# Spreading the interaction edges of a CIN recommender tower, splitting two more, and using z2 early

## What was changed

From chunk 5 on four edges (1, 3, 5, 4) instead of two are split into halves; the low halves of edges 3 and 5 are made by VectorE, those of 1 and 4 by GpSimd. For chunks 6 to 9 the contractions stand at slots spread over the whole chunk before, beginning ahead of it, and GpSimd's products, one tile earlier, and the gathers are spread as well. From chunk 1 on the turn of x0 reads a copy of its own (`flat`, 39 partitions), loaded after the five arrangements, and is a transpose instead of a float32 matmul. At the start one warm pass of TensorE more is made, and another once four of chunk 0's six gathers have landed. At the end z2 of the first 29 tiles is copied by ScalarE, and the first layer's product with it stands before the sum of the last tile; the warm pass there is gone, and the bias of the second layer comes after the last sum.

```diff
@@ -33,7 +33,9 @@
...
-HALVES = [1, 4]
+HALVES = [1, 3, 5, 4]
+VECTOR_LOWS, POOL_LOWS = [3, 5], [1, 4]
 WHOLE = 5
@@ -135,13 +137,14 @@
...
 FIRST_ORDER, FIRST_AT = [0, 1, 2, 3, 4, 5, 6], [6, 10, 14, 18, 22, 26, 30]
-SPLIT_ORDER, SPLIT_AT = [0, 2, 1, 3, 4, 5, 6], [9, 11, 14, 17, 24, 27, 30]
-HIGH_AT = [9, 17]
+SPLIT_ORDER, SPLIT_AT = [0, 2, 1, 3, 5, 4, 6], [9, 11, 14, 17, 26, 28, 30]
+HIGH_AT = [9, 13, 23, 24]
+LOW_AT = [15, 24]
 PAIRS_IN = [[0, 1, 2], [3, 4], [5, 6], []]
-WARM = 10
-WARM_AT_END = 1
+WARM = 11
+NEAR = 4
@@ -149,6 +152,10 @@
...
+KNOWN_TILES = NT - 3
+KNOWN = KNOWN_TILES * TR
+KNOWN_AT = SLOT0[NT - 1] + 6
@@ -156,8 +163,15 @@
...
 def order_of(q):
-    return FIRST_ORDER if q < FIRST else SPLIT_ORDER
+    return FIRST_ORDER if q < FIRST else SPLIT_ORDER if q == FIRST else SPREAD_ORDER
...
+SPREAD_ORDER, SPREAD_AT = [0, 2, 1, 3, 5, 4, 6], [-4, 2, 8, 14, 20, 25, 29]
+SPREAD_HIGH_AT = [-3, 8, 15, 17]
+SPREAD_LOW_AT = [10, 17]
+SPREAD_PAIRS_IN = [[0, 1, 2], [3], [4, 5], [6]]
@@ -169,15 +183,22 @@
...
     else:
-        for i, some in enumerate(PAIRS_IN):
+        ahead, lists = (0, PAIRS_IN) if q + 1 == FIRST else (1, SPREAD_PAIRS_IN)
+        for i, some in enumerate(lists):
             for e in some:
-                plan("pool_multiply", TILE0[q] + i, (q + 1, e))
+                plan("pool_multiply", TILE0[q] + i - ahead, (q + 1, e))
     if q + 1 >= WHOLE:
-        for e, k in zip(HALVES, HIGH_AT):
+        for e, k in zip(HALVES, HIGH_AT if q + 1 == FIRST else SPREAD_HIGH_AT):
             plan("high_pair", at(k), (q + 1, e))
-        plan("low_pair_last", TILE0[q], (q + 1, HALVES[0]))
-        plan("low_pair_first", TILE0[q] + 2, (q + 1, HALVES[1]))
-    ats = NEXT_AT if q == 0 else [at(k) for k in (FIRST_AT if q + 1 < FIRST else SPLIT_AT)]
+        for e, k in zip(VECTOR_LOWS, LOW_AT if q + 1 == FIRST else SPREAD_LOW_AT):
+            plan("vector_low_pair", at(k), (q + 1, e))
+        if q + 1 == FIRST:
+            plan("low_pair_last", TILE0[q], (q + 1, POOL_LOWS[0]))
+            plan("low_pair_last", TILE0[q] + 2, (q + 1, POOL_LOWS[1]))
+        else:
+            plan("low_pair_first", TILE0[q], (q + 1, POOL_LOWS[0]))
+            plan("low_pair_first", TILE0[q] + 2, (q + 1, POOL_LOWS[1]))
+    ats = NEXT_AT if q == 0 else [at(k) for k in (FIRST_AT if q + 1 < FIRST else SPLIT_AT if q + 1 == FIRST else SPREAD_AT)]
     for e, k in zip(order_of(q + 1), ats):
@@ -194,7 +215,7 @@
...
 EARLY_GATHERS = 12
-PER_PERIOD = [4] + [5] * 7 + [2, 2, 2, 5] * 6
+PER_PERIOD = [4] + [5] * 7 + [4, 3, 2, 2] * 6
...
@@ -385,7 +411,8 @@
...
-            sp.wait_ge(gathered[0], 16 * GATHERS[0])
+            sp.wait_ge(near, 16 * NEAR)
+            sp.wait_ge(gathered[0], 16 * (GATHERS[0] - NEAR))
             for i in range(FIRST_LOADS, PIECES):
@@ -405,6 +432,7 @@
...
                     load_tile(q, g)
+                sp.dma_start(flat[:, u, 0:cols(q)], fields[q - 1, 0:M, 0:cols(q)]).then_inc(flat_in[u], 16)
                 if q == 1:
@@ -425,7 +453,7 @@
...
                         out=emb[:, c * D:(c + 1) * D], out_offset=None, in_=table,
-                        in_offset=bass.IndirectOffsetOnAxis(ap=rows[:, c:c + 1], axis=0)).then_inc(gathered[q], 16)
+                        in_offset=bass.IndirectOffsetOnAxis(ap=rows[:, c:c + 1], axis=0)).then_inc(near if c < NEAR else gathered[q], 16)
@@ -473,11 +501,11 @@
...
                     sum_lanes(p - 2)
-                if p % 4 == 0 and p < NT:
+                if p % 4 == 0 and p < PACED:
                     gather_in(p)
...
                     multiply(q, e)
-                if p % 4 and p < NT:
+                if (p % 4 or p >= PACED) and p < NT:
                     gather_in(p)
@@ -513,6 +541,11 @@
...
+            def copy_z2():
+                act.wait_ge(z2_sum, KNOWN_TILES)
+                act.copy(z2t[:, 0:KNOWN], ps[:, Z2, 0:KNOWN]).then_inc(z2_set, 1)
@@ -563,6 +596,8 @@
...
                     relu_x1(i)
+                if s == KNOWN_AT:
+                    copy_z2()
             for t in due("relu_x2", NS):
@@ -580,6 +615,13 @@
...
+            def low_pair(q, e):
+                n, h = cols(q), HALVES.index(e)
+                dve.wait_ge(pair_high_set, halves_before(q, e) + 1)
+                dve.tensor_tensor(pair_low[:, h, 0:n], pair[:, e, 0:n], pair_high[:, h, 0:n].bitcast(F32),
+                                  ALU.subtract).then_inc(vector_low_set, 1)
@@ -611,7 +653,7 @@
...
                 dve.wait_ge(z2_sum, NT)
-                dve.tensor_copy(z2t[:, :], ps[:, Z2, 0:ROWS_PER_CORE]).then_inc(z2_set, 1)
+                dve.tensor_copy(z2t[:, KNOWN:], ps[:, Z2, KNOWN:ROWS_PER_CORE]).then_inc(z2_set, 1)
@@ -708,6 +750,8 @@
...
                     multiply(i, e)
+                for i, e in due("vector_low_pair", k):
+                    low_pair(i, e)
                 for i in due("split_x1", k):
@@ -749,12 +793,15 @@
...
                 else:
-                    pe.wait_ge(fac_in[q % 2][0], 16 * loads(q))
+                    pe.wait_ge(flat_in[q % 2], 16 * loads(q))
                 wait(pe, x0_set, q)
...
-                    mm = pe.matmul(ps[:, Z2, X0_AT + i * M:X0_AT + (i + 1) * M], fac[:, q % 2, 0, i * P:(i + 1) * P],
-                                   ident[0:KR, 0:KR:PER], start=True, stop=True)
+                    dst = ps[:, Z2, X0_AT + i * M:X0_AT + (i + 1) * M]
+                    if q == 0:
+                        mm = pe.matmul(dst, fac[:, 0, 0, i * P:(i + 1) * P], ident[0:KR, 0:KR:PER], start=True, stop=True)
+                    else:
+                        mm = pe.transpose(dst, flat[:, q % 2, i * P:(i + 1) * P], ident[0:M, 0:M])
                 mm.then_inc(x0_turned, 1)
@@ -766,7 +813,10 @@
...
                     h = HALVES.index(e)
-                    pe.wait_ge(pair_low_set, halves_before(q, e) + 1)
+                    if e in VECTOR_LOWS:
+                        pe.wait_ge(vector_low_set, (q - WHOLE) * len(VECTOR_LOWS) + VECTOR_LOWS.index(e) + 1)
+                    else:
+                        pe.wait_ge(pair_low_set, (q - WHOLE) * len(POOL_LOWS) + POOL_LOWS.index(e) + 1)
                     pe.matmul(ps[:, X1, 0:n], w1h[:, h, :], pair_high[:, h, 0:n], start=first, stop=False)
@@ -781,6 +831,9 @@
...
                 pe.wait_ge(x0_set, turns)
+                if t >= KNOWN_TILES:
+                    pe.wait_ge(z2_set, 1)
                 pe.matmul(ps[:, Z2, t * TR:(t + 1) * TR], x2r[:, t % SETS, :], ones[:, :], start=True,
@@ -793,9 +846,11 @@
...
-            def layer1_z2(m):
-                mm = pe.matmul(first_layer(m), wt1s[:, 1, m * P:(m + 1) * P], z2t[:, :], start=False, stop=(m % 2 == 1))
-                if m % 2 == 1:
+            def layer1_z2(m, r0, r1):
+                last = m % 2 == 1 and r1 == ROWS_PER_CORE
+                mm = pe.matmul(first_layer(m)[:, r0:r1], wt1s[:, 1, m * P:(m + 1) * P], z2t[:, r0:r1], start=False, stop=last)
+                if last:
                     mm.then_inc(h1_sum, 1)
@@ -824,9 +879,11 @@
...
             keep_warm(WARM, 4, X1)
+            pe.wait_ge(near, 16 * NEAR)
+            keep_warm(1, 4, X1)
             pe.wait_ge(pick_set, GROUPS)
-            pe.wait_ge(gathered[0], 16 * GATHERS[0])
+            pe.wait_ge(gathered[0], 16 * (GATHERS[0] - NEAR))
             each = GATHERS[0] * D
@@ -860,7 +917,7 @@
...
                 for j, e in due("contract", s):
-                    if j == WHOLE and e == HALVES[0]:
+                    if j == WHOLE and e in HALVES:
                         pe.wait_ge(w1_low, len(HALVES))
@@ -879,19 +936,21 @@
...
                 layer1_z1(m)
+            pe.wait_ge(z2_set, 1)
+            for m in range(N1):
+                layer1_z2(m, 0, KNOWN)
             *others, last = due("sum_x2", NS)
...
                 sum_x2(t, turns)
+            wait_consumed(NS - 5)
+            sum_x2(last, turns)
             for k, s in enumerate((NS - 3, NS - 4)):
...
                 layer2_bias(k)
-            wait_consumed(NS - 5)
-            keep_warm(WARM_AT_END, 4, Y_BANK)
-            sum_x2(last, turns)
-            pe.wait_ge(z2_set, 1)
+            pe.wait_ge(z2_set, 2)
             for m in range(N1):
-                layer1_z2(m)
+                layer1_z2(m, KNOWN, ROWS_PER_CORE)
             pe.wait_ge(h1_set, 1)
```

More of the change, by code:

```diff
@@ L236, in cin_kernel @@
         pair_low = sb("pair_low", [KR, len(HALVES), MAXC], F32R)
+        flat = sb("flat", [M, 2, MAXC])
         x0 = sb("x0", [P, NT, M])
@@ L271, in cin_kernel @@
         rows_set = sem("rows_set")
+        near = sem("near")
         gathered = [sem(f"gathered{q}") for q in range(NQ)]
@@ L274, in cin_kernel @@
         fac_in = [[sem(f"fac_in{u}_{g}") for g in range(GROUPS)] for u in range(2)]
+        flat_in = [sem(f"flat_in{u}") for u in range(2)]
         twice_set = sem("twice_set")
@@ L293, in cin_kernel @@
         pair_low_set = sem("pair_low_set")
+        vector_low_set = sem("vector_low_set")
         w1_high = sem("w1_high")
```

## What the kernel has to compute

```python
def _cin_layer(x0, xk, W, b):
    out = jnp.einsum('bhd,bmd,shm->bsd', xk, x0, W) + b[None, :, None]
    return jax.nn.relu(out)
...
x1 = _cin_layer(x0, x0, W1, b1)
x2 = _cin_layer(x0, x1, W2, b2)
p1 = x1.sum(axis=-1)
p2 = x2.sum(axis=-1)
...
e = jnp.stack([tbl_f[ids[:, f]] for f in range(39)], axis=1)   # 2048 x 39 x 16, float32
z = jnp.concatenate([p1, p2], axis=-1)                         # 2048 x 256
h = jnp.concatenate([z, dense_ctx], axis=1)                    # 2048 x 272
h = jnp.maximum(h @ W_top1 + b_top1, 0.0)                      # 512
h = jnp.maximum(h @ W_top2 + b_top2, 0.0)                      # 256
return h @ W_top3
```

## Baseline

| | |
|---|---|
| time, median of 3 runs | 343.05 us (340.85 to 347.18) |
| the profiled execution's own time | 343.01 us |
| its span on the slowest core (core 2) | 340.2 us |
| spans of the eight cores | 332.2 to 340.2 us |
| mean granted clock of core 2, of core 0 | 0.980, 0.995 |
| TensorE busy (core 2) | 319.0 us, 94% |
| VectorE busy | 287.4 us, 85% |
| ScalarE busy | 237.4 us, 70% |
| GpSimd busy | 189.0 us, 56% |
| turn of x0, in chunk 6's slots and two chunks later | starts at 198.8 and at 272.0 us |
| granted clock of core 0 from 16 to 22 us | 1.00 |

### Profiler output for the unedited kernel

The page is one execution under the profiler, slowest core; times in us unless marked ns, Lnnn a source line. Parts: engine busy times, 40 slices in busy tenths (PEclk is TensorE's granted clock), DMA queues, the critical chain, the costliest instruction groups (busy, mean ns, idle before and its releaser), DMA issues.

```text
span 340.1 us, 5033 instructions; the slowest of 8 cores (332.2 to 340.2 us)
## 1 busy us (share of the span) xinstructions
PE 319.0 (94%) x1338; PEld 235.3 (69%) x1338; DVE 287.4 (85%) x758; ACT 237.4 (70%) x843; POOL 189.0 (56%) x204
## 2 busy tenths in 40 slices
PE   8868998699899999979999999999999999999997
PEld 3646787577677687657876687668777787777755
DVE  4559989689989888987889888988899889999982
ACT  1345647668468777597787787787798788778950
POOL 6847557445654975679756975697615651111110
PEclk9999999699999999999999999999999999999999
DMA  6544313014018000500032000500050000000000
GB/s 176 146 111 79 78 21 75 5 23 145 4 26 277 13 4 21 146 3 3 1 80 90 4 2 21 147 4 2 4 157 5 2 2 0 0 3 1 0 0 0
DMA packets 13741, 15.99 MB, mean 47 GB/s; under 512 B 3940, under 2 KB 9056, under 8 KB 13713
## 3 DMA queue, kind: packets, MB, share of 16 engines
q1 hardware_dynamic: 10833, 14.99, 15.1%
q0 software_dynamic: 2880, 0.69, 2.6%
HBM read 14.40 MB, written 1.26 MB: 46 GB/s over the span
## 4 chain that ended last, share of the span: by engine, by line
PE 56%; DVE 18%; POOL 10%; ACT 6%; issue 6%; another core or an unknown queue 1%; DMA 1%; DVEq 0%; POOLq 0%
PE ps L856 14%; PE ps L860 13%; PE ps L857 13%; PE ps L775 8%; DVE lanes L656 8%; DVE lanes L668 7%; POOL pair L444 4%; ACT ps L557 4%; POOL emb L426 4%; PE ps L756 1%; DVE pair L581 1%; DVE z1t L609 1%; PE ps L807 1%; PE ps L784 1%
## 5 line engine op out<-in xcount | busy, mean ns | idle before, releaser
L557 ACT ACTIVATE ps<-ps,x 128x128 f32<-128x128 f32 x760 | 207.5, 364 | 72.1 <-PE ps L860 61.8
L856 PE MATMUL ps<-w2h,x1h 128*128 128x512 f32 (+1 forms) x320 | 147.4, 461 | 6.7 <-ACT x1h L507 2.7
L668 DVE TENSOR_TENSOR lanes<-ps,lanes 128x512 f32<-128x512 f32 x190 | 130.1, 685 | 17.8 <-ACT ps L557 13.6
L860 PE MATMUL ps<-w2h,x1l 128*128 128x512 f32 (+1 forms) x320 | 124.6, 389 | 0.8 <-DVE x1l L605 0.8
L857 PE MATMUL ps<-w2l,x1h 128*128 128x512 f32 (+1 forms) x320 | 124.2, 388 | 0.0
L426 POOL DMA_INDIRECT emb<-table,rows x90 | 94.2, 1047 | 34.1 <-issue 20.3
L656 DVE SCALAR_TENSOR_TENSOR lanes<-ps,x,lanes 128x128 f32<-128x128 f32 x360 | 101.5, 344 | 10.3 <-PE ps L860 7.6
L856 PEld LDWEIGHTS ps<-w2h,x1h 128*128 128x128 f32 x320 | 60.8, 190 | 36.2 <-issue 14.1
L457 POOL TENSOR_TENSOR lanes<-lanes 128x256 f32<-128x256 f32 x31 | 22.7, 732 | 92.1 <-DVE lanes L668 92.0
L857 PEld LDWEIGHTS ps<-w2l,x1h 128*128 128x128 f32 x320 | 60.9, 190 | 15.6 <-issue 7.7
L860 PEld LDWEIGHTS ps<-w2h,x1l 128*128 128x128 f32 x320 | 60.5, 189 | 14.1 <-DVE x1l L605 1.5
(11 more groups left out here) (57 smaller groups left out, 131.6 us busy)
## 6 DMA issues: line engine op xcount, KB each, us to landing
fac<-fields SPq DMA_DIRECT2D x30, 234.0 KB
w2f<-w SPq DMA_DIRECT2D x4, 512.0 KB
fac<-fields SPq DMA_DIRECT2D x15, 117.0 KB
emb<-table,rows POOLq DMA_INDIRECT x90
fields<-emb SPq DMA_DIRECT2D x18, 53.6 KB
wt1s<-wt SPq DMA_DIRECT2D x1, 512.0 KB
wt2s<-wt SPq DMA_DIRECT2D x1, 512.0 KB
w2f<-w SPq DMA_DIRECT2D x1, 448.0 KB
```

Source lines behind the costliest of these rows:

```text
L557: act.activation(lane, lane, ACT.Copy, scale=x0[:, t, m:m + 1]).then_inc(scaled, 1)
L668: dve.tensor_tensor(own, bank(s), own, ALU.add).then_inc(added, 1)
L856: pe.matmul(dst, hi, w2h[:, w], start=True, stop=False)
L860: pe.matmul(dst, lo, w2h[:, w], start=False, stop=True).then_inc(bank_full, 1)
```

## Forecast, written ahead of the run

TensorE and VectorE together were taken to bound the kernel from the fourth chunk on. 343.05 - 6.5 (middle) - 2 (end) - 0.5 (start) = 334 us, given as 335, range 330.5 to 340.

## On the chip

Run time went up by 2.9%.

The changed kernel takes 351.41 us (median of 4 runs, 350.0 to 352.94) beside 341.95 us (median of 4, 340.32 to 347.18) for the kernel before: 1.029 times as long, 95% interval 1.0215 to 1.0373. It is slower by about 9.5 us.

What follows compares the result with a forecast made beforehand.

Steps and rivals of the forecast that it cites:

- A split edge costs TensorE three passes of 0.23 us instead of 0.86: Two more split edges on TensorE: 0.3 us less a chunk, 1.6 us over five chunks.
- The transpose halves the turn of x0: TensorE's x0 turn of 0.83 us a chunk about halves, 2 us in all with the early chunks.
- Spreading gives back about half of the waits: Of 2 us of waits a chunk, where TensorE's and VectorE's extra work bunches, 1 us goes, 5 us in all.
- The two low halves bring VectorE's need to 34.2 us and give back 2 us: Two added low halves a chunk on VectorE bring its need to 34.2 us, giving back some 2 us of the gain.
- The price of 0.6 us a half: Time forecast on VectorE for each of the two added low halves in a chunk: 0.6 us.
- The end gains 2 us: Warm pass of 1.05 us goes; of z2's layer, 3.48 us, all but some 0.8 moves ahead: some 2 us gained.
- The start gains 0.5 us: A warm pass between the first gathers shortens TensorE's idle time on the slow core; counted as 0.5 us.
- The way named to the other side: VectorE, 1.2 us more in five chunks, delays TensorE: 8 us added against 4 saved, 347 us; slower given 0.03.

## Afterwards

### Why the prediction was wrong

The forecast was 335 us, a gain of 7 to 8; measured was a loss of 9.5 us, 1.029 times the kernel before (1.0215 to 1.0373).

The main cause: the slots of the new halves were too close to their use, so TensorE stood before split edges whose low halves were not made (in chunks 5 to 8, 1.0 to 1.9 us before edge 5 of each). Moving one contraction, edge 5's of chunks 6 to 9, from slot 20 to slot 23 and changing nothing else took 7.3 us from the stretches of chunks 5 to 8 (150.9 to 143.6 us) and brought the time from 351.4 to 346.7 us, from 1.029 to 1.012 times the kernel before. The rest lay in chunk 4, where chunk 5 is prepared. With three of GpSimd's gathers moved out of that chunk and its late low half ahead of the gathers as well, chunk 4 fell from 42.3 to 39.9 us; with the gathers moved and chunk 5 prepared as before the change (edges 3 and 5 whole, the old slots and GpSimd's old order), to 37.2 us. In these stretches that is 12.4 us together: the 9.6 us that the change lost, and 2.8 us that it gains without the waits. The kernel's time doesn't show that gain: the last kernel, with edge 5 at slot 23 as well, took 336.5 to 346.2 us in four runs, median 341.8. With edge 5 at slot 23, the gathers moved and chunk 5 split at four edges it took 341.9 us, 1.0005 times the kernel before.

Point by point, with what the forecast said:

- A split edge costs TensorE three passes of 0.23 us instead of 0.86. Right: 0.23 each; and with the wait gone, chunks 5 and 6, with four split edges prepared in them, take 35.7 and 35.6 us against 35.9 with two, 0.2 to 0.3 less as forecast. But the wait ahead of the first pass, up to 1.9 us, was not in the sum, and chunks 7 and 8 lose more than that even without it (below).
- The transpose halves the turn of x0. Right: 0.37 instead of 0.83 us for four tiles.
- Spreading gives back about half of the waits, 1 us a chunk. This is the step that failed. I took each engine's work per chunk, 34.6 and 33.0 us, and called the rest waits that an even spread would fill. But the engines work in program order, VectorE runs up to six banks behind TensorE, and the new low half of edge 5 stood at VectorE's step 17 for a use at slot 20. TensorE, free to be six banks ahead, had to stop until it was only three ahead. With edges 3 and 5 left whole, chunks 5 to 7 went from 36.9 to 35.9 us; 0.46 of that is the transpose, so the spread is worth some 0.5 us a chunk, half of what I gave it. The waits took back more than that: 37.2 and 37.1 us in chunks 5 and 6, 39.2 and 37.4 in 7 and 8.
- The two low halves bring VectorE's need to 34.2 us and give back 2 us. The load by itself was harmless in two chunks: with the same halves and the later slot, chunks 5 and 6 took 35.7 and 35.6 us, less than before the change. The price of 0.6 us a half came from a row that reads PSUM; alone the half adds just that (0.61 us on the chain), but it reads two SBUF operands, and where GpSimd's subtraction had begun shortly before it, in chunks 7 and 8, it took 1.44 to 1.60 us. With edge 5 at slot 23 TensorE then still waited 0.7 and 0.6 us there for a bank that VectorE had not emptied, and these two chunks took 36.5 and 35.8 us against 35.9 and 35.4 with edges 3 and 5 whole. Over chunks 5 to 8 the two more split edges so gave nothing: 143.6 against 143.1 us. The cost of the collision is read from the traces, on all cores; no run removes it alone.
- GpSimd was not in my sum at all. In chunk 4's first tile it had four gathers (4.8 us) instead of two, ahead of the pair of edge 3, which was now wanted earlier, since ScalarE had to make its high half at slot 13. Putting only the late low halves ahead of the gathers made it worse (44.3 us): ScalarE then stood 4.9 us before that pair.
- The end gains 2 us. Measured 0.2: from last bank to end 16.4 and 16.2 us, medians of the eight cores. The early part of z2's layer did not leave the path: its 1.76 us stand in front of the last sum, where the warm pass of 1.05 us stood, the bias, 1.05 us, moved behind that sum, and at the 2.4 GHz level the old product took 1.99 us, not the 3.48 of the slow core that I took for the saving. Behind the other products of the first layer the kernels need 10.1 and 10.0 us to the end at that level.
- The start gains 0.5 us. First bank at 21.9 us before, 22.3 after. A core still fell to the 1.2 GHz level, now at 22 to 28 us (granted clock 0.51), after 3.3 us of waiting for its first pair, past the place of the warm pass.
- The way named to the other side, 347 us by VectorE's load, had the sign right and the mechanism wrong: the same load costs nothing in chunks 5 and 6 once edge 5 stands three slots later, and some 0.5 us a chunk in 7 and 8, where the collision is. A loss was given a chance of 0.03.

### What to carry to other kernels

When work moves between engines that run in program order, a sum per engine isn't enough: for each new semaphore, take the producer's place, add how far it may lag behind the consumer (here a ring of six banks), and see whether the product is there. Measured here: with two slots between VectorE's half and its use TensorE stood 0.9 to 1.2 us, with three 1.0 us (1.8 to 1.9 where the half itself took 1.5), with four 0.02 to 0.16 us, with six not at all. Then follow the inputs back, to the pair on GpSimd and to the gather ahead of it; a fix at the last link alone moved the wait here, twice. A change that spreads one chunk's work into another's tiles moves every deadline of that chunk's inputs too.

### What the runs showed of the hardware that was not expected

A VectorE subtraction of 117x512 with both operands in SBUF takes 0.68 us alone and ended 0.56 us after GpSimd's own subtraction, listed with 1.53 us, where it began 0.3 us into it; beside a gather in issue it kept 0.67 to 0.73 us. Where VectorE began first, GpSimd was held up: its subtraction, begun 0.09 to 0.10 us after VectorE's, took 1.73 to 1.74 us instead of 1.27, in all 32 cases of the four kernels that had this order in chunk 4, and VectorE's kept 0.68 to 0.69. GpSimd's 128x128 lane sum, begun while such a half ran, took 0.78 to 0.79 us instead of 0.46.

Behind one pause of 1.85 to 1.90 us before edge 5 in chunk 7, in a stretch that was busy otherwise, six of eight cores fell to the 1.2 GHz level for some microseconds (granted clock 0.59 over 4 us on core 4), which cost 1.2 us of the stretch; the other two had pauses of 1.85 and 1.87 us and kept 2.4 GHz. Behind the pauses of 1.0 us in chunks 5 and 6 no core fell, and with edge 5 at slot 23, where these pauses are gone, all eight cores were granted 1.00 from 140 to 290 us.

A transpose of a 39x128 float32 tile is one instruction where the float32 matmul on the 117 partitions was two: 0.09 us each against 0.21 for the pair.
